# A decoder layer on one core: the reciprocals and v of self-attention laid out by 32x32 transposes and transfers

## The diff under test

VectorE transposes the rows of k and v that hold v in blocks of 32x32 (`sp_vt`), and eight transfers put the blocks in their places in `a_v` (`sp_v`, now on the sync queue). The reciprocals go into a tile of 128x32, which VectorE transposes in blocks too (`sa_rT`); four transfers store it to DRAM (`so_store`), and four more read it back, each to 32 partitions at once, into `a_rd` (`so_load`). TensorE's `sp_v` and `so_rd`, their copies on ScalarE and their turns in the four banks are gone. GpSimd sets the 128x32 tile to zero once. The order tables of all engines are new.

```diff
+            def so_store(i):
+                sp.wait_ge(*sa.after("dve", "rT", i))
+                for a in range(Q4):
+                    sp.dma_start(recips[i][0:TT * HS, a * L:(a + 1) * L], a_rT[a * L:a * L + TT * HS, :]).then_inc(st_r, 16)
+            def so_load(i):
+                sp.wait_ge(st_r, 16 * Q4 * (i + 1))
+                for c in range(KC):
+                    sp.wait_ge(*so.after("dve", f"y{c}", i - 1))
+                for r in range(Q4):
+                    sp.dma_start(a_rd[r * L:(r + 1) * L, :, :].rearrange("p c q -> p (c q)"),
+                                 recips[i][4 * r:4 * (r + 1), :].rearrange("(o j) q -> o (j q)", o=1).to_broadcast([L, KC * T])).then_inc(ld_rd, 16)
+            def sp_v(i):
+                sp.wait_ge(*sp_.after("dve", "vt", i))
+                for c in range(KC):
+                    sp.wait_ge(*so.after("pe", f"pv{c}", i - 2))
+                for b in range(Q4):
+                    for g in range(2):
+                        sp.dma_start(a_v[i % 2][b * L:(b + 1) * L, :, g * L:(g + 1) * L],
+                                     a_vt[(2 + g) * L:(3 + g) * L, :].rearrange("p (t b l) -> p b t l", t=TT, b=Q4)[:, b]).then_inc(ld_v[i % 2], 16)
...
-            def sp_v(i):
-                for c in range(KC):
-                    act.wait_ge(*so.after("pe", f"pv{c}", i - 2))
-                copied(sp_, "sp", "v", i, flat(a_v[i % 2]), TT * 2 * L)
-            def so_rd(i):
-                for c in range(KC):
-                    act.wait_ge(*so.after("dve", f"y{c}", i - 1))
-                copied(so, "so", "rd", i, flat(a_rd))
...
+            def sp_vt(i):
+                dve.wait_ge(*sp_.after("act", "k", i))
+                if i >= 1:
+                    dve.wait_ge(ld_v[(i - 1) % 2], 16 * 2 * Q4 * ((i - 1) // 2 + 1))
+                nc.vector.transpose(a_vt[2 * L:P, :], a_k[i % 2][2 * L:P, :]).then_inc(sp_.sem["dve"], 1)
             def sa_inv(i, u):
...
-                dve.wait_ge(*so.after("pe", "rd", i - 1))
-                nc.vector.reciprocal(a_r[:, qt, :, :], a_sum[:, qt, :, :]).then_inc(sa.sem["dve"], 1)
-                dve.wait_ge(*sa.after("dve", f"inv{u}", i))
-                nc.vector.tensor_copy(a_rb[:, qt, :, :, :], a_r[:, qt, :, :].unsqueeze(3).to_broadcast([P, KC, 4, L])).then_inc(sa.sem["dve"], 1)
+                nc.vector.reciprocal(a_r[:, 0:TT * HS].rearrange("p (r c t) -> p t c r", r=4, c=KC)[:, qt], a_sum[:, qt, :, :]).then_inc(sa.sem["dve"], 1)
+            def sa_rT(i):
+                for u in ("A", "B"):
+                    dve.wait_ge(*sa.after("dve", f"inv{u}", i))
+                if i >= 1:
+                    dve.wait_ge(st_r, 16 * Q4 * i)
+                nc.vector.transpose(a_rT[:, :], a_r[:, :]).then_inc(sa.sem["dve"], 1)
             def so_y(i, c):
                 dve.wait_ge(*so.after("pe", f"pv{c}", i))
-                dve.wait_ge(*so.after("act", "rd", i))
+                dve.wait_ge(ld_rd, 16 * Q4 * (i + 1))
...
-            def sp_v(i):
-                free("sp", "v", i)
-                pe.wait_ge(*sp_.after("act", "k", i))
-                dst, vT = bank("sp", "v", i), a_k[i % 2]
-                for t in range(TT):
-                    last = nc.tensor.transpose(dst[:, t * 2 * L:(t + 1) * 2 * L], vT[2 * L:P, t * P:(t + 1) * P], ident[2 * L:P, 2 * L:P])
-            def so_rd(i):
-                free("so", "rd", i)
-                for u in ("A", "B"):
-                    pe.wait_ge(*sa.after("dve", f"wide{u}", i))
-                for c in range(KC):
-                    for qt in range(TT):
-                        last = nc.tensor.transpose(bank("so", "rd", i)[:, c * T + qt * P:c * T + (qt + 1) * P], a_rb[:, qt, c, :, :].rearrange("p r l -> p (r l)"), ident[:, :])
```

More of the change, by code:

```diff
@@ new lines @@
+        sp.norm0.1 sp.norm1.1 sp.veps.2 sp.rstd.2 sp.norm0.2 sp.norm1.2 sp.veps.3 sp.rstd.3 sp.norm0.3 sp.norm1.3
+        xp.veps.0 xp.rstd.0 xp.norm0.0 xp.norm1.0 sp.veps.4 sp.rstd.4 pro.pieces.0 sp.norm0.4 sp.norm1.4 xs.hi0.0
+        xs.d0.0 xs.mid0.0 xs.lo0.0 xs.hi1.0 xs.d1.0 xs.mid1.0 xs.lo1.0 xp.veps.1 xp.rstd.1 xp.norm0.1 xp.norm1.1
+        sp.veps.5 sp.rstd.5 xp.xb2.0 xp.xb2.1 xs.hi0.1 xs.d0.1 xs.mid0.1 xs.lo0.1 sp.norm0.5 sp.norm1.5 pro.int0.0
+        pro.t1.0 xs.hi1.1 xs.d1.1 xs.mid1.1 xs.lo1.1 xp.veps.2 xp.rstd.2 xp.norm0.2 xp.norm1.2 f1.var1.0 f1.rr1.0
@@ L441, in decoder_kernel @@
         ld_up = sem("ld_up")
+        ld_v = [sem(f"ld_v{n}") for n in range(2)]
+        st_r = sem("st_r")
+        ld_rd = sem("ld_rd")
         ld_sh = sem("ld_sh")
@@ L484, in group @@
             return head_at(0, r) // 4
+        recips = [nc.dram_tensor(f"recips{i}", (TT * HS, P), F32).ap() for i in range(B)]
         block = ctx.enter_context(nc.Block())
@@ L521, in _ @@
             sp.dma_start(fb2_s[:, :, :], fb2.to_broadcast([P, TT * D]).rearrange("p (t d) -> p t d", t=TT)).then_inc(ld_fb, 16)
+            sp_v(0)
+            so_store(0)
+            so_load(0)
+            sp_v(1)
+            sp_v(2)
+            so_store(1)
+            so_load(1)
+            so_store(2)
+            so_load(2)
+            sp_v(3)
+            sp_v(4)
+            so_store(3)
+            so_load(3)
+            so_store(4)
+            so_load(4)
             f2_store(0, 0)
+            sp_v(5)
+            so_store(5)
+            so_load(5)
             f2_store(0, 1)
+            sp_v(6)
             f2_store(1, 1)
+            so_store(6)
+            so_load(6)
             f2_store(1, 0)
+            sp_v(7)
+            f2_store(2, 1)
+            so_store(7)
+            so_load(7)
             f2_store(2, 0)
             f2_store(3, 0)
-            f2_store(2, 1)
             f2_store(3, 1)
             f2_store(4, 0)
+            f2_store(4, 1)
             f2_store(5, 0)
-            f2_store(4, 1)
             f2_store(5, 1)
@@ L740, in _ @@
             sp_rstd(4)
+            pro_pieces()
             sp_norm(4)
@@ L754, in _ @@
             xp_norm(2)
-            xp_b2(1)
             f1_quant(0, 1)
+            xs_split(2, 0)
             f1_quant(0, 0)
+            xs_split(2, 1)
+            xp_b2(2)
+            sp_rstd(6)
+            f1_scale(0, 0)
             f1_scale(0, 1)
-            xs_split(2, 0)
-            xp_b2(2)
-            f1_scale(0, 0)
-            xs_split(2, 1)
+            f1_b2(0)
+            pro_t2()
             sp_norm(6)
-            pro_t2()
-            f1_b2(0)
             f1_quant(1, 0)
             f1_quant(1, 1)
-            f1_scale(1, 0)
             xp_rstd(3)
             xp_norm(3)
-            f1_scale(1, 1)
-            xp_b2(3)
-            f1_b2(1)
-            f2_rms(0, 1)
             f2_rms(0, 0)
             f2_quant(0, 0)
+            sp_rstd(7)
+            f2_rms(0, 1)
+            f2_quant(0, 1)
             xp_rstd(4)
-            sp_rstd(7)
-            f2_quant(0, 1)
+            f2_scale(0, 0)
+            f1_scale(1, 1)
+            f1_scale(1, 0)
             xp_norm(4)
+            f2_scale(0, 1)
             xs_split(3, 0)
-            f2_scale(0, 0)
+            sp_norm(7)
+            f1_b2(1)
             xs_split(3, 1)
-            sp_norm(7)
+            f1_quant(2, 0)
             xs_split(4, 0)
-            f2_scale(0, 1)
-            f1_quant(2, 0)
-            xp_b2(4)
-            f1_scale(2, 0)
-            f1_quant(2, 1)
+            xp_b2(3)
             xs_split(4, 1)
@@ L794, in _ @@
             f2_quant(1, 1)
+            f1_scale(2, 0)
+            f1_quant(2, 1)
+            xp_rstd(5)
+            f2_quant(1, 0)
+            xp_norm(5)
+            xp_b2(4)
+            f1_scale(2, 1)
             f2_scale(1, 1)
-            f2_quant(1, 0)
+            xs_split(5, 0)
             f2_scale(1, 0)
-            f1_scale(2, 1)
-            xp_rstd(5)
-            xp_norm(5)
+            f1_quant(3, 1)
             f1_quant(3, 0)
-            f1_quant(3, 1)
-            xs_split(5, 0)
+            f1_scale(3, 1)
+            xs_split(5, 1)
             f2_rms(2, 1)
-            xs_split(5, 1)
+            f2_rms(2, 0)
             f2_quant(2, 1)
-            f1_scale(3, 1)
-            f2_rms(2, 0)
+            xp_rstd(6)
             f2_quant(2, 0)
-            xp_rstd(6)
+            f2_scale(2, 0)
+            f1_scale(3, 0)
             xp_norm(6)
+            xp_b2(5)
+            f1_b2(2)
             f2_scale(2, 1)
-            f1_scale(3, 0)
-            f1_b2(2)
+            f1_b2(3)
             f1_quant(4, 1)
+            f1_quant(4, 0)
+            f1_scale(4, 1)
+            f1_b2(4)
             xs_split(6, 0)
-            f1_b2(3)
-            xp_b2(5)
+            xs_split(6, 1)
+            f2_rms(3, 0)
+            f2_rms(3, 1)
             xp_b2(6)
-            f2_scale(2, 0)
-            xs_split(6, 1)
-            f1_quant(4, 0)
-            f2_rms(3, 1)
+            f2_quant(3, 0)
+            f2_quant(3, 1)
             xp_rstd(7)
-            f2_quant(3, 1)
             xp_norm(7)
-            f2_rms(3, 0)
```

(429 more changed lines are left out.)

777 lines of the change are left out of this document (355 added, 422 removed).

## What the kernel has to compute

```python
# x (8, 256, 256), ctx (8, 77, 192); all f32
def attn(x):                       # 8 heads of 128, 2 groups of k and v, latent width 32
    q = (x @ wq).reshape(B, T, 2, 4, 128)
    k_lat = (x @ wk_down).reshape(B, T, 2, 32)
    v_lat = (x @ wv_down).reshape(B, T, 2, 32)
    k = einsum('bkhl,ld->bkhd', k_lat, wk_up)
    v = einsum('bkhl,ld->bkhd', v_lat, wv_up)
    probs = softmax(where(causal, q . k * 128 ** -0.5, lowest))
    return (probs . v).reshape(B, T, 1024) @ wo

def xattn(x, ctx):                 # 16 heads of 16 over 77 tokens, then relu MLP
    a = softmax((x @ Wq + bq) . (ctx @ Wk + bk) * 0.25) . (ctx @ Wv + bv)
    return relu(a @ W1 + b1) @ W2 + b2

def ffn(x):                        # rmsnorm, rounding to 8 bits, ternary weights
    h = gelu(bitlinear(x, w1, b1))
    return bitlinear(h, w2, b2)

x = x + attn(layernorm(x))
x = x + xattn(layernorm(x), ctx)
x = x + ffn(layernorm(x))
```

## Where the time went without the edit

| | before |
|---|---|
| time, median of three | 301.38 us |
| span of the profiled execution | 299.8 us |
| PE busy | 283.1 us (94%) |
| DVE, ACT, POOL busy | 224.0, 237.7, 173.0 us |
| chain that ended last, share by engine | PE 71%, POOL 9%, DVE 7%, issue 6%, DMA 3%, ACT 2% |
| L2053, transposes of the reciprocals (PE) | x32, 275 ns each |
| L1989, transposes of v (PE) | x16, 248 ns each |
| L880, copies of the two out of PSUM (ACT) | a_rd x8, 4.8 us; a_v x8, 2.3 us |
| L1465, the widening of the reciprocals (DVE) | x16, 5.1 us |

### Its profile

The page is one execution under the profiler, slowest core; times in us unless marked ns, Lnnn a source line. Parts: engine busy times, 40 slices in busy tenths (PEclk is TensorE's granted clock), DMA queues, the critical chain, the costliest instruction groups (busy, mean ns, idle before and its releaser), DMA issues.

```text
span 299.8 us, 9750 instructions
## 1 busy us (share of the span) xinstructions
PE 283.1 (94%) x3458; PEld 228.7 (76%) x3470; DVE 224.0 (75%) x423; ACT 237.7 (79%) x641; POOL 173.0 (58%) x368
## 2 busy tenths in 40 slices
PE   7897999999999999999999999999999999999664
PEld 6465777787888887779798888788878877788443
DVE  1149758585765655999948888898687979999994
ACT  0669988977289578999998769997888798698682
POOL 8234058154746691387745584526538878767861
PEclk9999999999999999999999999999999999999999
DMA  7999100000000000000000000000000000010012
GB/s 212 343 366 357 57 1 3 2 0 2 3 3 3 2 2 2 1 2 2 1 21 20 3 2 20 2 4 2 17 3 3 8 12 2 2 38 20 20 52 70
DMA packets 12103, 12.67 MB, mean 42 GB/s; under 512 B 1685, under 2 KB 11289, under 8 KB 12057
## 3 DMA queue, kind: packets, MB, share of 16 engines
q1 hardware_dynamic: 10648, 11.40, 11.6%
q10 hardware_dynamic: 1408, 0.67, 0.8%
HBM read 9.96 MB, written 2.10 MB: 40 GB/s over the span
## 4 chain that ended last, share of the span: by engine, by line
PE 71%; POOL 9%; DVE 7%; issue 6%; DMA 3%; ACT 2%; SPq 1%; DVEq 0%; POOLq 0%; ACTq 0%
PE bank L1947 8%; PE bank L2141 8%; PE bank L2150 7%; PE bank L2029 7%; PE quad L2114 5%; PE bank L2132 5%; PE quad L2008 4%; PE bank L1953 4%; PE quad L2091 3%; PE bank L2041 3%; PE bank L2170 3%; DMA xres<-in_x 3%; PE bank L2189 2%; PE bank L1941 2%; PE bank L1980 2%
## 5 line engine op out<-in xcount | busy, mean ns | idle before, releaser
L964 ACT ACTIVATE c_p<-quad 77x512 f32<-77x512 f32 x64 | 33.8, 596 | 7.3 <-PE quad L2118 7.3
L927 ACT ACTIVATE a_p<-bank 128x512 f32<-128x512 f32 x48 | 27.2, 608 | 7.7 <-PE bank L2029 7.4
L918 ACT ACTIVATE a_sB<-quad,a_nmB 128x256 f32<-128x256 f32 x64 | 29.8, 491 | 4.2 <-DVE a_nmB L1454 4.1
L2141 PE MATMUL bank<-c_y,xw_s 128*128 128x128 f32 x256 | 32.0, 278 | 0.4 <-DVE c_y L1520 0.4
L2141 PEld LDWEIGHTS bank<-c_y,xw_s 128*128 128x128 f32 x256 | 30.1, 192 | 1.4 <-issue 1.0
L2150 PE MATMUL bank<-xw_s,c_h 128*128 128x256 f32 x128 | 30.8, 383 | 0.0
L1501 DVE TENSOR_REDUCE c_nm<-quad 128x16 f32<-128x1232 f32 x16 | 23.0, 1436 | 7.6 <-PE quad L2091 7.3
L2150 PEld LDWEIGHTS bank<-xw_s,c_h 128*128 128x128 f32 x128 | 23.2, 190 | 3.1 <-ACT c_h L973 0.2
L1604 DVE SCALAR_TENSOR_TENSOR f_h<-bank,f_s,fb_s 128x512 f32<-128x512 f32 x28 | 20.4, 743 | 6.9 <-PE bank L2170 4.1
L918 ACT ACTIVATE a_sA<-a_mA,a_nmA 128x128 f32<-128x128 f32 x64 | 25.2, 411 | 0.0
L973 ACT ACTIVATE c_h<-bank,xb_s 128x128 f32<-128x128 f32 x64 | 18.3, 374 | 7.1 <-PE bank L2141 7.1
(11 more groups left out here) (167 smaller groups left out, 778.1 us busy)
## 6 DMA issues: line engine op xcount, KB each, us to landing
out<-f_o SPq DMA_DIRECT2D x16, 128.0 KB, 1.7
xres<-in_x SPq DMA_DIRECT2D x1, 1536.0 KB, 10.0
c_p<-in_wqT SPq DMA_DIRECT2D x2, 512.0 KB, 7.0
c_p<-in_wo SPq DMA_DIRECT2D x1, 1024.0 KB, 9.7
f_h<-in_fw1T SPq DMA_DIRECT2D x1, 1024.0 KB, 12.2
fw_t<-in_fw2T SPq DMA_DIRECT2D x1, 1024.0 KB, 11.2
xw_s<-in_xw SPq DMA_DIRECT2D x2, 512.0 KB, 9.4
fb_s<-in_fb SPq DMA_DIRECT2D x1, 512.0 KB, 6.4
```

What stands on the lines that cost most here:

```text
L918: nc.scalar.activation(s[:, r, c, :], scores, ACT.Exp, bias=nm[:, r, c:c + 1], accum_out=a_sum[:, qt, c, r:r + 1]).then_inc(sa.sem["act"], 1)
L927: nc.scalar.activation(dst, src, ACT.Copy).then_inc(sa.sem["act"], 1)
L964: nc.scalar.activation(c_p[0:M, :, qt * P:(qt + 1) * P].rearrange("p (c j g) t -> p c j g t", c=KC, g=Q2)[:, :, j, :, :], quad[0:M, j, :]. ...
L2141: last = mm(bank("xm", f"w1{t}", i)[:, m * P:(m + 1) * P], xw1_s[:, c, m * P:(m + 1) * P], c_y[:, t, c, :], start=c == 0, stop=c == KC - 1)
```

## Expected

The prediction took TensorE to bound the kernel where the change acts. From 301.4 us it took 5.7 us of transposes and added 1.5 us of waits for the reciprocals, giving 297.2 us, range 294.8 to 301.0 us.

## On the chip

The edit cost 6.7% of the run time.

The kernel became slower: 324.35 us, the median of four runs (319.54 to 326.17), against 301.19 us for the kernel before; the ratio is 1.067 with a 95% interval of 1.063 to 1.072. Executions over 1.5% above the fastest of the same kernel do not enter the ratios and the comparisons: of these four that leaves 319.54 and 323.44 us, whose middle, 321.5 us or 20.3 us over the kernel before, is used from here on. The profiled execution is the longest of the four, 326.17 us, so its trace shows somewhat more than the ratio tells: its mean granted clock is 0.957, and that of the 319.54 and 323.44 us executions 0.968.

The account below looks back on a forecast made before the run.

Parts of the forecast that it names:

- TensorE bounds the kernel: Where the change acts, TensorE is busy 59.69 of 60 us (30 to 90 us) and 59.89 of 60 (150 to 210).
- 5.7 us of transposes off a full TensorE: Per batch, four transposes of reciprocals (0.44 us) and two of v (0.27 us) leave TensorE; 8 x 0.71 = 5.7 us.
- v has a long way to its use and costs nothing: In every batch, v's transfers have long before v is used, so they were charged no time.
- the size of the round trip: Reciprocals to HBM and back: about 3.5 us for store plus load, nearer 5 us with four issues each way.
- all waits for it were charged 1.5 us: VectorE stands 1 to 2 us before the reciprocals' product in some batches, mostly hidden by TensorE's queued work; 1.5 us charged.
- The other way that was foreseen: Round trip stops VectorE, then TensorE, about 1 us per batch beyond queued work: 303.5 us; slower by over 0.2% had chance 0.13.

## Review

### Why the prediction was wrong

**That TensorE bounds the kernel and that the transposes come off it was right.** The prediction took 5.7 us of transposes off a full TensorE. With the changed kernel's own instructions and no fall of the clock (the run with v's transfers only moved, granted clock 1.00) TensorE is busy 279.1 us, against 283.1 us before, also at 1.00. The saving is 4.0 us by that pair, so the term was of the right kind and 1.7 us too large. With both pieces back on TensorE in the new orders it is busy 285.5 us, but its profile holds all 64 matmuls of one product (17.6 us), and those of the other two only 52 of them (15.2 and 14.9 us); less these 2.4 us, this pair gives 4.0 us too.

**The step that failed first: "v has a long way to its use and costs nothing".** Each of v's eight transfers per batch holds the sync queue for 0.6 us to be issued, so one batch of v holds it for 5.1 us, though each lands 1.8 us after its issue. The queue goes in order, and the new order puts v's transfers right in front of the reciprocals' stores in batches 0, 1, 5 and 7. Only the time to land was looked at, not the time to issue. Where the reciprocals went back to TensorE and v stayed on transfers, the kernel still took 310.1 us, 6.1 us over the same orders with both on TensorE (303.98 us). Where v went back to TensorE and the reciprocals stayed on their trip, it took 305.56 us instead of about 321.5.

**The second step: the size of the round trip.** The time from the ready reciprocals to their use was put at 3.5 to 5 us, and all waits for it were charged 1.5 us. In batch 5 it is 10.9 us from the ready reciprocals to the product in the changed kernel: 2.3 us behind v's issues, 3.2 us to issue four stores, 2.6 us for four loads, the rest for landing. With v's transfers moved away the same trip is 7.5 us, of which the four stores take 1.7 us and the four loads 3.05 us to issue, so it was undersized even then, by the issues. Of the 3.4 us between the two trips 2.3 us are the wait behind v; the longer issue of the stores is most of the rest, and its cause is not shown. VectorE has less other work than that placed behind the reciprocals and then stands, 24.0 us over all batches in the changed kernel and still 12.4 us with v's transfers moved away.

**The main cause of the measured outcome is that v's transfers and the reciprocals' share one in-order queue, and v's issues, 5.1 us a batch, delay reciprocals for which VectorE, and then TensorE, wait.** Two runs show it from both sides. With the same instructions and v's transfers only moved out from in front of the reciprocals, the kernel took 307.69 us instead of about 321.5 (319.54 to 326.17 over its four executions). With v laid out by TensorE it took 305.56 us, and with transfers added in v's old places, which nothing reads, 325.05 us. Neither cost alone would do: over the new orders with both pieces on TensorE (303.98 us) the reciprocals' trip alone adds 1.6 us net of its saving and v's transfers alone 6.1 us, and the two together 17.5 us. A smaller part, 2.4 us, is the new orders of the steps without any transfer; what in them costs it was not looked for.

**The other way that was foreseen came out, in size too small.** The prediction named as its strongest rival that the trip stops VectorE and then TensorE, with 8 us of waits against 5.7 us saved and a time of 303.5 us (301.4 - 5.7 + 8 is 303.7), and gave slower a chance of 0.13. The mechanism was right. What it missed is that v's issues lengthen the trip, and that the waits pull the clock down. Between the profiled executions, 299.8 us before and 324.4 us for the changed kernel's longest execution, the difference is 24.6 us: TensorE's idle time grew from 16.7 to 34.1 us (+17.4), its busy time fell by 4.0 us (from 283.1 to 279.1 us) for the work taken away, and rose by 11.2 us (from 279.1 to 290.3 us for the same instructions) where the mean granted clock was 0.957 instead of 1.00. The 279.1 us are those of the run with v's transfers only moved.

The same 5 us of batch 5's work, from just before the output projection, in the changed kernel and in the one with v's transfers moved (window in us, its length, busy us of PE, PEld, DVE, ACT and POOL, granted clock, DMA share, GB/s):

```profile
184.00:189.00 5.00, 4.67 (x23) 3.57 (x27) 4.15 (x9) 0.53 (x2) 0.00 (x0) 0.50 0.03 5
```

```profile
173.50:178.50 5.00, 4.63 (x52) 3.78 (x41) 4.83 (x10) 1.88 (x5) 1.08 (x4) 1.00 0.03 5
```

After TensorE had stood for 3.5 us, its granted clock was 0.50, that is 1.2 GHz, and the eight matmuls of the output projection took 3.78 us instead of 1.99. In these five microseconds it started 23 matmuls instead of 52. The Trainium skill, "TensorE: Matmul & The Clock Gate", section "HAM oscillation — how this bites in real kernels", describes a kernel whose waits for DMA throttle TensorE so that the next work starts slow; here the trace agrees, with 0.50 behind a 3.5 us wait.

The Trainium skill, "DMA: Bandwidth & Descriptors", section "Issuing engines are not separate DMA queues", says of the sequencer's time to start a DMA that it "is usually small relative to the DMA itself". For these transfers the trace does not agree: one issue of v takes 0.60 us beside the 1.8 us in which it lands, and eight issues take 5.07 us. The measurement decides.

### What to carry to other kernels

Before work goes from a full engine to transfers, count the issues as well as the latency: transfers per batch times the time of one issue on the queue, and what stands behind them in that queue. Short transfers that somebody waits for soon belong in front of those that have time, and a dependent pair of store and load needs as many microseconds of other work behind it on the waiting engine as it takes (here 7.5 us with v's transfers out of the way). If TensorE waits for it, add the slow clock afterwards, which in the profiled execution was 11.2 us on top of 17.4 us of added idle time.

### What was not expected of the hardware

- An issue on the sync queue takes 0.42 us for a store of 16 rows or a load to 32 partitions and 0.60 us for a transfer of v (medians; up to 1.6 us). With 2, 64 and 8 KB of data the time does not go with the size. Eight of v's issues hold the queue for 5.07 us, though each transfer lands 1.8 us after its issue.
- Issues became slower at times: the four stores of the reciprocals took 3.19 us right behind v's eight issues, and 1.70 us with v's transfers moved away; with transfers in v's place that nothing reads they took 3.23 us. But in batches 1 and 7 of the changed kernel they took 1.97 and 1.82 us right behind v's issues, in the kernel with v on TensorE four stores took up to 2.88 us, and four loads took 3.05 us where no transfer of v was near. So v is not shown to be the reason, and it stays open.
- The same instructions kept TensorE busy for 279.1 us at clock 1.00 and for 290.3 us at a mean of 0.957.
